# Fused feed-forward and attention kernel: the last score of each chunk and the transposes change places in TensorE's program

## The chip, the cores and the metric

The kernel runs on one core of one Trainium2 chip. The metric is the device time in microseconds (us) of one execution.

## The reference

A tensor x of 2 sequences × 1024 tokens × 128 channels goes through three residual steps: `x + 0.5·ffn(norm(x))`, `x + attention(norm(x))`, `x + 0.5·ffn(norm(x))`. The change touches attention alone:

```python
q, k, v: 16 heads of 8 channels, from norm(x) @ W_qkv_v.T @ W_qkv_u.T
scores = einsum('bhtd,bhsd->bhts', q, k) / sqrt(8)
y = einsum('bhts,bhsd->bhtd', softmax(scores), v)
x = x + y @ W_o_v.T @ W_o_u.T
```

The feed-forward (`ffn`) is a shared SwiGLU expert and 32 routed ones, one of them per token.

## The kernel before, in words

Five engines run programs of their own, tied by semaphores: TensorE (PE), VectorE (DVE), ScalarE (ACT), GpSimd (POOL) and the DMA queue of SyncE (SP). The order is `ffn(0)`, `attention()`, `ffn(1)`.

**Units and chunks.** Attention is cut into 16 units (`UNITS`). A unit u is one group of four heads and one half (512) of a sequence's queries. It walks over the 1024 keys in 8 chunks c of 128 keys (`CHUNKS`). One chunk of a unit is:

- four score matmuls, one for each head (`scores(u, c, k)`, L1182): 128 keys × 512 queries into one bank of PSUM. The contraction has 51 rows: 48 of q and k in parts, and 3 that subtract the row maximum. By `HEAD_OF_STEP` the steps k = 0, 1 use heads 2, 3, which lie in rows 64 and up of the array, and k = 2, 3 use heads 0, 1, in rows 0 and up.
- four exponentials on ACT (L674), one for each score, into `prob` (recorded as `arena`).
- `weigh(u, c)` (L1191): the probabilities times the values, four f32 matmuls beside each other in columns, recorded as eight. It waits for all four exponentials of its chunk, so PE runs `weigh(u, c - 1)` in chunk c. It adds up into bank 6 over the unit.

**Row maxima of the next unit.** Scores need the row maximum of every query, and this is computed a unit ahead, in 16 blocks: `max_scores(j, part)` (L1170), two matmuls of 128 queries × 512 keys, fills one of two PSUM pairs, `pair[j % 2]`, and DVE's `row_max(j)` (L914) reduces 128 × 1024 to a column. In every chunk two blocks stand beside the scores (`blocks_beside`): the first lies in the array's rows 0 and up, the second in rows 64 and up. A block's first matmul waits for the `row_max` of the block two before it. From chunk 4 of unit 14 on there are no blocks left.

**The ring of score banks.** The scores, the transposed output `o` and the transposed maxima `m` share three PSUM banks, in the order in which `bank_users()` lists them. Each user waits (`bank_free`) for the reader of the user three places before: for a score that is its exponential, for `m` ACT's `m_out` (L659), for `o` DVE's `store_norm`.

**Once in each unit.** The sums of the unit before leave in this order: in chunk 0 PE runs the last `weigh` of unit u-1, and ACT copies bank 6 to `oT` (`sums_out`, L691) between the third and the fourth exponential. In chunk 2 PE transposes it (`o_transpose`, L1199), and DVE normalises it (`store_norm`, a reciprocal at L921 and a product at L924). In DVE's program `store_norm` stands between the two `row_max` of chunk 2. In chunk 5 PE transposes the maxima for unit u+1 (`m_transpose`, L1205), ACT copies them (`m_out`), and SP loads them into the stacks of q. In units 14 and 15 PE also has the output projection and transposes of the next norm at the end of some chunks (the table `beside`; `out_transpose` L1216, `project_out` L1225, `next_norm` L977).

**PE's order in a chunk**, before: M stands for a `max_scores`, 0 or 1 for the block of the chunk, S for a score, W for `weigh` of the chunk before:

```
M0 S0  M0 S1  S2  W  [o or m transpose]  M1 S3  M1  [beside]
```

Of the kernel before, what the change touches and what calls it, by code (L numbers as in the profile page):

```python
# [35 lines left out]
GH = 4  # L36
# [4 lines left out]
STEPS = CHUNKS * GH  # L41
# [13 lines left out]
def max_block(s):  # L55

    low_high, pair_of_tile, tile = s % 2, s // 2 % 2, s // 4
    return 2 * low_high + pair_of_tile, tile


def blocks_beside(u, c):

    at = [MBLOCKS * (u + 1) + AHEAD + 2 * c + i for i in range(2)]
    return [j for j in at if j < MBLOCKS * UNITS]
# [3 lines left out]
O_CHUNK, M_CHUNK = 2, 5  # L68


def bank_users():

    users = [("m", 0)]
    for u in range(UNITS):
        for c in range(CHUNKS):
            users += [("score", STEPS * u + GH * c + k) for k in range(GH - 1)]
            if c == O_CHUNK and u:
                users.append(("o", u - 1))
            if c == M_CHUNK and u + 1 < UNITS:
                users.append(("m", u + 1))  # L80
            users.append(("score", STEPS * u + GH * c + GH - 1))
    return users + [("o", UNITS - 1)]


# [23 lines left out]
def at_least(eng, sem, value):  # L108

    if not isinstance(value, int) or value > 0:  # L110
        eng.wait_ge(sem, value)


def build(nc, x_in, w_qkv_v, w_qkv_ut, w_o_v, w_o_ut, gate_w, sh_gate, sh_up, sh_down, r_gate, r_up, r_down, out):
# [3 lines left out]
    with ExitStack() as ctx:  # L118
        def sb(name, shape, dt=F32):
            return ctx.enter_context(nc.sbuf_tensor(name, shape, dt))  # L120
# [51 lines left out]
        score = sb("score", [P, TILES])  # L172
# [372 lines left out]
        def _(act):  # L545
            def xnT_out(use, g, b):

                act.wait_ge(xnT_ps, use * QUADS + g + 1)
                nc.scalar.activation(xnT[:, g * BANK:(g + 1) * BANK], b, ACT.Copy).then_inc(xnT_ready, 1)
# [60 lines left out]
            def attention():  # L610
# [44 lines left out]
                def m_out(u):  # L655

                    act.wait_ge(mT_ps, u + 1)
                    at_least(act, m_loaded[(u - 1) % 2], 32 * ((u + 1) // 2))
                    nc.scalar.activation(mT[:, :], ring_bank("m", u)[0:3 * MBLOCKS, 0:P // 2].bitcast(BF16), ACT.Copy).then_inc(mT_ready, 1)  # L659

                def yT_out(g):

                    act.wait_ge(yT_ps, g + 1)
                    nc.scalar.activation(xnT[:, g * BANK:(g + 1) * BANK], bank[3], ACT.Copy).then_inc(yT_ready, 1)

                def unit(u):

                    turns_left = UNITS - u
                    for c in range(CHUNKS):
                        for k in range(GH):  # L670
                            i = c * GH + k
                            act.wait_ge(score_ps, STEPS * u + i + 1)
                            at_least(act, pv_done, CHUNKS * u + c - 1)
                            nc.scalar.activation(prob[c % 2 * GH + HEAD_OF_STEP[k]], ring_bank("score", STEPS * u + i), ACT.Exp,  # L674
                                                 scale=SCALE).then_inc(prob_ready, 1)
                            if i == 2 and u:
                                sums_out(u - 1)
                            if i == GH * M_CHUNK + 2 and turns_left > 1:
                                m_out(u + 1)

                            if turns_left == 2 and i == 28:
                                yT_out(0)
                            if turns_left == 1 and i in (0, 16):
                                yT_out({0: 1, 16: 2}[i])
                            if turns_left == 1 and i in (24, 28):
                                xnT_out(2, {24: 0, 28: 1}[i], bank[3])

                def sums_out(u):
                    act.wait_ge(pv_done, CHUNKS * (u + 1))
                    at_least(act, o_ps, u)  # L690
                    nc.scalar.activation(oT[:, :], bank[6], ACT.Copy).then_inc(oT_ready, 1)  # L691
# [5 lines left out]
                for u in range(UNITS):  # L697
                    unit(u)
# [267 lines left out]
        def _(pe):  # L966
# [146 lines left out]
            def attention():  # L1113
# [34 lines left out]
                def bank_free(kind, i):  # L1148

                    turn = TURN_OF[kind, i] - 3  # L1150
                    if turn < 0:
                        return
                    kind, i = USERS[turn]
                    if kind == "score":
                        pe.wait_ge(prob_ready, i + 1)
                    elif kind == "o":
                        pe.wait_ge(o_normed, i + 1)
                    else:
                        pe.wait_ge(mT_ready, i + 1)

                def max_scores(j, part):

                    u, (h, t) = j // MBLOCKS, max_block(j % MBLOCKS)
                    g, half, a, l = u // 2, u % 2, h // 2, h % 2
                    rows, r = slice(HALF * a, HALF * a + QK_ROWS), g % STACKS
                    if part == 0:
                        if j % (2 * MBLOCKS) == 0:
                            pe.wait_ge(stack_loaded[r], 16 * 12 * (g // STACKS + 1))
                        at_least(pe, smax_read, j - 1)
                    ins = nc.tensor.matmul(pair[j % 2][:, part * BANK:(part + 1) * BANK], q_stack[r][rows, half, l, t * P:(t + 1) * P],  # L1170
                                           k_stack[r][rows, l, part * BANK:(part + 1) * BANK], start=True, stop=True)
                    if part == 1:
                        ins.then_inc(smax_ps, 1)

                def scores(u, c, k):

                    h, r, half = HEAD_OF_STEP[k], u // 2 % STACKS, u % 2
                    a, l = h // 2, h % 2
                    rows = slice(HALF * a, HALF * a + QK_ROWS + M_ROWS)
                    i = STEPS * u + GH * c + k  # L1180
                    bank_free("score", i)
                    nc.tensor.matmul(ring_bank("score", i), k_stack[r][rows, l, c * P:(c + 1) * P],  # L1182
                                     q_stack[r][rows, half, l, :], start=True, stop=True).then_inc(score_ps, 1)

                def weigh(u, c):

                    pe.wait_ge(prob_ready, STEPS * u + GH * (c + 1))
                    if c == 0:
                        at_least(pe, oT_ready, u)
                    for h in range(GH):  # L1190
                        ins = nc.tensor.matmul(bank[6][32 * h:32 * (h + 1), :], v_grp[u // 2 % 2][:, c, h, :], prob[c % 2 * GH + h],  # L1191
                                               start=(c == 0), stop=(c == CHUNKS - 1))
                    ins.then_inc(pv_done, 1)

                def o_transpose(u):
                    pe.wait_ge(oT_ready, u + 1)
                    bank_free("o", u)
                    for t in range(4):
                        ins = nc.tensor.transpose(ring_bank("o", u)[:, t * P:(t + 1) * P], oT[:, t * P:(t + 1) * P], identf[:, :])  # L1199
                    ins.then_inc(o_ps, 1)  # L1200
# [38 lines left out]
                def unit(u):  # L1239

                    if u % 2 == 0:
                        pe.wait_ge(vgrp_ready, u // 2 + 1)
                    pe.wait_ge(m_loaded[u % 2], 32 * (u // 2 + 1))

                    for c in range(CHUNKS):
                        blocks = blocks_beside(u, c)
                        for part in range(2):
                            for j in blocks[0:1]:
                                max_scores(j, part)
                            scores(u, c, part)  # L1250
                        scores(u, c, 2)
                        if c:
                            weigh(u, c - 1)
                        elif u:
                            weigh(u - 1, CHUNKS - 1)
                        if c == O_CHUNK and u:
                            o_transpose(u - 1)
                        if c == M_CHUNK and u + 1 < UNITS:
                            m_transpose(u + 1)
                        for j in blocks[1:2]:  # L1260
                            max_scores(j, 0)
                        scores(u, c, 3)
                        for j in blocks[1:2]:
                            max_scores(j, 1)
                        for work, quad_done in beside.get((UNITS - u, c), ()):
                            work(quad_done)

# [51 lines left out]
```

## Time and profile before

| | us |
|---|---|
| median of 3 runs | 678.38 |
| lowest, highest | 676.42, 681.59 |
| the profiled execution, its own time | 678.38 |
| the profiled execution's span, first to last instruction | 676.6 |
| its mean granted clock of TensorE, share of full speed | 0.916 |

The profiled execution took the median time, and 1.8 us of it lie outside its span. Busy times of engines overlap, so they do not add up to the span. In the timeline each row has a start, a length, an engine, a line and in brackets the idle time of that engine before it, with who ended it. Rows with a count over one are merged: their length runs from the first one's start to the last one's end.

### The profile page before, as it was taken

How to read it: one execution, taken by the hardware profiler on the slowest of the kernel's cores; microseconds unless marked ns; L12 is line 12 of the kernel's file. 1: busy time of each engine (PE TensorE's matmuls, PEld its weight loads, DVE VectorE, ACT ScalarE, POOL GpSimd, SP SyncE). 2: the span in 40 equal slices, each digit the busy share in tenths (PEclk: the TensorE clock that was granted, in tenths of full speed). 3: DMA queues.
4: the chain of work that ended last, by engine and by line, in shares of the span. 5: the costliest groups of instructions: out<-in, count | busy, mean ns of one | idle time of the engine just before them, and what ended most of it. 6: DMA issues, size and time to landing. Idle time of an engine off the chain costs nothing.

```text
span 676.6 us, 11663 instructions
## 1 busy us (share of the span) xinstructions
PE 573.9 (85%) x3560; PEld 206.0 (30%) x3560; DVE 454.8 (67%) x815; ACT 376.0 (56%) x816; POOL 144.0 (21%) x228
## 2 busy tenths in 40 slices
PE   2984999824589999999999999999999968589991
PEld 2643445412121122222222222222223444434440
DVE  6542334347378999999999999999992557124442
ACT  2211344313404988888988888888888821023340
POOL 2471245513500000000000000000000004414442
PEclk9988999957755999999999999999999969879996
DMA  9995223123321000101000010000000000111114
GB/s 231 325 342 161 82 83 85 44 64 108 141 77 48 2 2 3 47 1 43 8 15 35 1 49 2 2 1 3 1 2 2 1 0 29 46 31 56 50 40 134
DMA packets 52295, 40.56 MB, mean 60 GB/s; under 512 B 4905, under 2 KB 49598, under 8 KB 52240
## 3 DMA queue, kind: packets, MB, share of 16 engines
q1 hardware_dynamic: 49168, 35.58, 17.8%
q0 software_dynamic: 3072, 4.28, 2.0%
q8 instruction: 30, 0.49, 0.3%
q14 instruction: 25, 0.20, 0.1%
HBM read 26.85 MB, written 14.88 MB: 62 GB/s over the span
## 4 chain that ended last, share of the span: by engine, by line
PE 53%; DVE 16%; issue 10%; DMA 8%; ACT 6%; SPq 2%; another core or an unknown queue 2%; POOL 2%; POOLq 0%; DVEq 0%; ACTq 0%
PE bank L1191 13%; PE pair L1170 12%; DVE rowmax L914 9%; PE pair L1061 7%; PE bank L1182 5%; PE bank L1078 4%; ACT arena L674 4%; DMA xe<-rows 3%; PE pair L1070 3%; PE pair L985 2%; POOL rows L467 1%; PE bank L1049 1%; PE bank L1199 1%; PE pair L977 1%
## 5 line engine op out<-in xcount | busy, mean ns | idle before, releaser
L914 DVE TENSOR_REDUCE rowmax<-pair 128x1 f32<-128x1024 f32 x256 | 301.7, 1219 | 29.2 <-PE pair L1170 24.4
L674 ACT ACTIVATE arena<-bank 128x512 f32<-128x512 f32 x512 | 271.5, 605 | 48.9 <-PE bank L1182 43.6
L1182 PE MATMUL bank<-q_stack,k_stack 51*128 51x512 bf16 x512 | 164.9, 388 | 4.1 <-ACT arena L674 1.2
L1170 PE MATMUL pair<-k_stack,q_stack 48*128 48x512 bf16 x512 | 153.6, 407 | 15.0 <-DMA k_stack<-k_parts 5.2
L1191 PE MATMUL bank<-arena 128*32 128x512 f32 x1024 | 137.5, 609 | 0.2 <-ACT arena L674 0.2
L474 POOL DMA_INDIRECT y<-yb,slot_token x64 | 62.9, 982 | 100.0 <-ACT yb L587 82.3
L864 DVE TENSOR_TENSOR arena<-pair,arena 128x256 f32<-128x256 f32 x64 | 27.2, 424 | 82.2 <-ACT arena L582 65.4
L1170 PEld LDWEIGHTS pair<-k_stack,q_stack 48*128 48x128 bf16 x512 | 29.6, 95 | 155.4 <-DVE rowmax L914 130.8
L1061 PE MATMUL pair<-w_exp,xeT 128*64 x128 | 69.1, 623 | 0.4 <-ACT xeT L577 0.4
L1063 PE MATMUL pair<-w_exp,xeT 128*64 128x512 f32 x128 | 69.2, 623 | 0.0
L1182 PEld LDWEIGHTS bank<-q_stack,k_stack 51*128 51x128 bf16 x512 | 39.2, 94 | 66.8 <-ACT arena L674 56.2
L501 POOL TENSOR_TENSOR mpart<-zeros,rowmax 128x16 bf16<-128x16 f32 x16 | 3.5, 222 | 248.1 <-DVE rowmax L914 248.1
L587 ACT ACTIVATE yb<-bank 128x128 f32<-128x128 f32 x64 | 17.8, 277 | 54.1 <-PE bank L1080 48.3
L467 POOL DMA_INDIRECT rows<-xn,slot_i x32 | 31.2, 974 | 74.0 <-DVE slot_i L836 65.1
L977 PE MATMUL pair<-identf,xn 128*128 128x128 f32 x48 | 11.3, 392 | 40.7 <-DVE xn L746 40.3
L1078 PE MATMUL bank<-w_exp,arena 128*64 x256 | 41.6, 285 | 0.2
L1080 PE MATMUL bank<-w_exp,arena 128*64 128x128 f32 x256 | 41.6, 286 | 0.0
L582 ACT ACTIVATE arena<-pair 128x256 f32<-128x256 f32 x64 | 24.6, 385 | 28.3 <-PE pair L1063 27.4
L1015 PE MATMUL bank<-w_sh,arena 128*128 128x128 f32 x128 | 19.0, 311 | 13.9 <-DVE xres L806 12.4
L1191 PEld LDWEIGHTS bank<-arena 128*32 128x32 f32 x1024 | 20.2, 108 | 32.0 <-issue 30.9
L1078 PEld LDWEIGHTS bank<-w_exp,arena 128*64 128x64 f32 x256 | 26.2, 136 | 9.9 <-issue 6.1
L1070 PE MATMUL pair<-identf,arena 128*128 128x128 f32 x128 | 28.0, 300 | 0.0
(135 smaller groups left out, 534.2 us busy)
## 6 DMA issues: line engine op xcount, KB each, us to landing
xe<-rows SPq DMA_DIRECT2D x64, 66.0 KB
w_exp<-in_r_gate SPq DMA_DIRECT2D x4, 1024.0 KB
w_exp<-in_r_up SPq DMA_DIRECT2D x4, 1024.0 KB
w_exp<-in_r_down SPq DMA_DIRECT2D x8, 512.0 KB
rows<-empty_row SPq DMA_DIRECT2D x1, 2112.0 KB, 11.6
rows<-empty_row SPq DMA_DIRECT2D x32, 66.0 KB
xnT<-y SPq DMA_DIRECT2D x8, 256.0 KB, 3.5
q_parts<-arena SPq DMA_DIRECT2D x12, 128.0 KB, 2.6
```

Source lines behind the costliest of these rows:

```text
L467: nc.gpsimd.indirect_dma_start(rows_dram[n], bass.IndirectOffsetOnAxis(slot_i[:, t:t + 1].bitcast(U32), 0), xn[:, t, :], None).then_inc(sc ...
L474: nc.gpsimd.indirect_dma_start(y_dram[n], bass.IndirectOffsetOnAxis(slot_token[:, r:r + 1].bitcast(U32), 0), yb[r % 4][:, :], None, bounds ...
L674: nc.scalar.activation(prob[c % 2 * GH + HEAD_OF_STEP[k]], ring_bank("score", STEPS * u + i), ACT.Exp, scale=SCALE).then_inc(prob_ready, 1)
L914: nc.vector.tensor_reduce(rowmax[u % 2][:, m:m + 1], pair[j % 2][:, :], AX_X, ALU.max).then_inc(smax_read, 1)
L1061: nc.tensor.matmul(bank[r % 2][0:PAGE, :], xeT[r % 2][:, 0:PAGE], w_exp[:, bass.ds(e, 2 * INNER)], start=True, stop=True)
L1063: nc.tensor.matmul(bank[r % 2][PAGE:P, :], xeT[r % 2][:, PAGE:P], w_exp[:, j * WROW:j * WROW + 2 * INNER], start=True, stop=True).then_inc ...
L1070: ins = nc.tensor.transpose(bank[2 + r % 2][:, c * P:(c + 1) * P], h_sb[r % 2][:, c * P:(c + 1) * P], identf[:, :])
L1078: nc.tensor.matmul(bank[(4, 7)[r % 2]][0:PAGE, 0:P], hT_sb[r % 2][:, c * P:c * P + PAGE], w_exp[:, bass.ds(e + at, P)], start=(c == 0), st ...
L1080: ins = nc.tensor.matmul(bank[(4, 7)[r % 2]][PAGE:P, 0:P], hT_sb[r % 2][:, c * P + PAGE:(c + 1) * P], w_exp[:, j * WROW + at:j * WROW + at ...
L1170: ins = nc.tensor.matmul(pair[j % 2][:, part * BANK:(part + 1) * BANK], q_stack[r][rows, half, l, t * P:(t + 1) * P], k_stack[r][rows, l, ...
L1182: nc.tensor.matmul(ring_bank("score", i), k_stack[r][rows, l, c * P:(c + 1) * P], q_stack[r][rows, half, l, :], start=True, stop=True).the ...
L1191: ins = nc.tensor.matmul(bank[6][32 * h:32 * (h + 1), :], v_grp[u // 2 % 2][:, c, h, :], prob[c % 2 * GH + h], start=(c == 0), stop=(c == ...
```

## The change

Inside a chunk the fourth score moves ahead of `weigh` and the transposes, and so does the second block of row maxima, so that each of the four scores stands beside one matmul of a block. The list of bank users follows: a transpose now takes its bank after the fourth score of its chunk. ACT's `m_out` moves two exponentials later, from behind the third of chunk 5 to behind the first of chunk 6. DVE's, POOL's and SP's programs stay as they are. PE's order in a chunk becomes:

```
M0 S0  M0 S1  M1 S2  M1 S3  W  [o or m transpose]  [beside]
```

```diff
@@ bank_users()
         for c in range(CHUNKS):
-            users += [("score", STEPS * u + GH * c + k) for k in range(GH - 1)]
+            users += [("score", STEPS * u + GH * c + k) for k in range(GH)]
             if c == O_CHUNK and u:
                 users.append(("o", u - 1))
             if c == M_CHUNK and u + 1 < UNITS:
                 users.append(("m", u + 1))
-            users.append(("score", STEPS * u + GH * c + GH - 1))
@@ ScalarE, unit(u)
-                            if i == GH * M_CHUNK + 2 and turns_left > 1:
+                            if i == GH * M_CHUNK + 4 and turns_left > 1:
                                 m_out(u + 1)
@@ TensorE, unit(u)
+                    def beside_scores(blocks, c, first):
+                        for part in range(2):
+                            for j in blocks:
+                                max_scores(j, part)
+                            scores(u, c, first + part)
+
                     for c in range(CHUNKS):
                         blocks = blocks_beside(u, c)
-                        for part in range(2):
-                            for j in blocks[0:1]:
-                                max_scores(j, part)
-                            scores(u, c, part)
-                        scores(u, c, 2)
+                        beside_scores(blocks[0:1], c, 0)
+                        beside_scores(blocks[1:2], c, 2)
                         if c:
                             weigh(u, c - 1)
                         elif u:
@@
                             o_transpose(u - 1)
                         if c == M_CHUNK and u + 1 < UNITS:
                             m_transpose(u + 1)
-                        for j in blocks[1:2]:
-                            max_scores(j, 0)
-                        scores(u, c, 3)
-                        for j in blocks[1:2]:
-                            max_scores(j, 1)
                         for work, quad_done in beside.get((UNITS - u, c), ()):
                             work(quad_done)
```

## Rows read from the trace of the kernel before

**Rows 1.** The page: span, and granted clock in 40 slices, in tenths.
```profile
span 676.6 us, 11663 instructions
...
PEclk9988999957755999999999999999999969879996
```

**Rows 2.** Ten units: length; busy PE, PEld, DVE, ACT, POOL (instructions); clock, DMA share, GB/s.
```profile
280.77:483.52 202.75, 197.99 (x1332) 44.76 (x1330) 193.43 (x181) 175.94 (x341) 13.24 (x55) 1.00 0.04 14
```

**Rows 3.** Timeline, plain chunk of unit 1: start us, length us, engine, line.
```profile
241.37 3.61 DVE L914 TENSOR_REDUCE rowmax<-pair 128x1 f32<-128x1024 f32 x3
...
241.98 0.39 PE L1170 MATMUL pair<-k_stack,q_stack 48*128 48x512 bf16 x1
...
242.63 0.09 PEld L1170 LDWEIGHTS pair<-k_stack,q_stack 48*128 48x128 bf16 x1 [0.55 <-DVE rowmax L914]
...
242.64 0.39 PE L1182 MATMUL bank<-q_stack,k_stack 51*128 51x512 bf16 x1
...
242.87 0.59 PE L1182 MATMUL bank<-q_stack,k_stack 51*128 51x512 bf16 x2
...
243.39 1.06 PE L1191 MATMUL bank<-arena 128*32 128x512 f32 x8
...
242.62 2.35 DVE L914 TENSOR_REDUCE rowmax<-pair 128x1 f32<-128x1024 f32 x2
```

**Rows 4.** Timeline, chunks 4 and 5 of unit 14, which have no row maxima.
```profile
507.92 0.61 PE L1182 MATMUL bank<-q_stack,k_stack 51*128 51x512 bf16 x3
...
508.34 2.06 ACT L674 ACTIVATE arena<-bank 128x512 f32<-128x512 f32 x4 [0.32 <-PE bank L1182]
...
509.00 0.39 PE L1182 MATMUL bank<-q_stack,k_stack 51*128 51x512 bf16 x1 [0.47 <-ACT arena L674]
509.31 1.06 PE L1191 MATMUL bank<-arena 128*32 128x512 f32 x8
510.31 0.23 PE L1205 MATMUL bank<-identb,mpart 128*128 128x128 bf16 x1
```

**Rows 5.** Timeline, chunk 2 of unit 9, the transpose of `oT` and its normalisation.
```profile
401.20 0.66 PE L1199 MATMUL bank<-identf,oT 128*128 128x128 f32 x4
...
401.89 0.26 DVE L921 RECIPROCAL rden<-bank 128x16 f32<-128x16 f32 x1
...
402.43 4.76 DVE L914 TENSOR_REDUCE rowmax<-pair 128x1 f32<-128x1024 f32 x4
...
403.19 1.06 PE L1191 MATMUL bank<-arena 128*32 128x512 f32 x8
```

**Rows 6.** Timeline of PE and ACT, chunks 0 and 1 of unit 1, where bank 6 is copied.
```profile
232.98 1.06 PE L1191 MATMUL bank<-arena 128*32 128x512 f32 x8
...
235.60 1.07 PE L1191 MATMUL bank<-arena 128*32 128x512 f32 x8
...
234.12 0.62 ACT L691 ACTIVATE oT<-bank 128x512 f32<-128x512 f32 x1
234.60 2.09 ACT L674 ACTIVATE arena<-bank 128x512 f32<-128x512 f32 x4
```

**Rows 7.** Timeline, chunks 5 and 6 of unit 0, where the maxima are transposed.
```profile
226.54 0.23 PE L1205 MATMUL bank<-identb,mpart 128*128 128x128 bf16 x1
...
226.70 0.39 PE L1170 MATMUL pair<-k_stack,q_stack 48*128 48x512 bf16 x1
...
226.81 0.27 ACT L659 ACTIVATE mT<-bank 48x128 bf16<-48x128 bf16 x1
...
228.10 1.06 PE L1191 MATMUL bank<-arena 128*32 128x512 f32 x8
```

**Rows 8.** Timeline, end of chunk 6 and chunk 7 of unit 14, with an output transpose.
```profile
513.18 0.66 PE L1216 MATMUL pair<-identf,xn 128*128 128x128 f32 x4
...
513.77 0.60 PE L1182 MATMUL bank<-q_stack,k_stack 51*128 51x512 bf16 x3
...
514.30 1.07 PE L1191 MATMUL bank<-arena 128*32 128x512 f32 x8
```

## The prediction

> **What bounds the kernel now.** Read the page first, for its span and TensorE's clock. [rows 1] give 676.6 us in 40 slices of 16.9. The clock stands at 5 to 7 tenths in slices 9 to 13, up to 220 us, and at 9 from slice 14 to slice 32, which ends at 541. The units of attention fill that second stretch, so the loops below are read at the full clock. Then the busy times by stretch: ten units take 202.75 us, so one takes 20.28, and DVE is busy for 193.43 of it, 95%, ahead of TensorE's pipelined matmuls and of ACT with 175.94 [rows 2]. That looks like a kernel bound by its row maxima. The timeline tells more. In a plain chunk [rows 3] two row maxima can follow each other at 1.14 us (2.35 for two, less the 1.21 to 1.23 of one), so a chunk could take 2.28. But three in a row take 3.61, so they start 1.20 apart: DVE waits a little once a chunk, since the block that it wants is computed only after `weigh`. A plain chunk takes 2.40.
>
> Now the same kernel where no row maxima are left [rows 4]. S3 starts at 507.92, its exponential at 508.34, and S2 of the next chunk at 509.00, after 0.47 us idle that an exponential ended: it takes the bank of that S3, three places before. `weigh` follows at 509.31 and holds TensorE until 510.31. So 1.08 (score, exponential, release) + 0.31 (score to `weigh`) + 1.00 = 2.39 us for a chunk, with DVE idle. **There are two loops of nearly one length**: one through DVE, 2.40, and one through three banks, ACT and `weigh`, 2.39. Taking DVE's away frees 0.01.
>
> **The plain chunk after the change.** S3 now stands ahead of `weigh`, and three users before it is S0 of its own chunk. Count from the chunk's first matmul: S0 at 0, its exponential ends so that S3 starts at 1.08, `weigh` at 1.39, the next chunk at 2.39. The loop is as long as before. `weigh` waits for nothing later: the exponentials of the chunk before are over by then. DVE's loop: block matmul to row maximum 0.64 (241.98 to 242.62), row maximum to row maximum 1.14, row maximum to the next block in that pair 1.26 (241.37 to 242.63), block to `weigh` 0.22 + 0.31, `weigh` 1.00 [rows 3]. That is 4.57 for two chunks, 2.28 for one, below 2.39. DVE is ahead, and the bank loop decides. S2 no longer runs alone, which saves TensorE about 0.2 us of its own work in a chunk, and this is worth nothing while it waits for an exponential. Per unit the five plain chunks took 20.28 − 2.99 − 2.62 − 2.56 = 12.11 (the three others follow) and will take 5 × 2.39 = 11.95: −0.16, times 14, is −2.2 us. This small term could be from −2.2 to 0, as the difference sits at the start of a unit, where TensorE has waits of its own that may remain.
>
> **Chunk 2, the transpose of oT.** Before, from the transpose (401.20) to the next `weigh` (403.19) are 1.99, with `weigh` ahead of it 2.99 [rows 5]. The transpose ended at 401.86 and DVE took it at 401.89, right behind a row maximum: nobody waited. After: the first row maximum of the chunk starts at 0.64 and ends at 1.86, and by DVE's unchanged order `store_norm` is next. But the transpose is now behind all four scores and `weigh`: it starts at 2.39, ends at 3.05, and DVE stands idle from 1.86 to 3.09. The second row maximum, which needs nothing but DVE, starts 0.54 later (401.89 to 402.43), at 3.63. TensorE goes on at 2.98 with the next chunk's first block, and then its second block needs that pair free: 3.63 + 1.26 = 4.89. `weigh` is at 4.89 + 0.53 = 5.42, which is 4.03 behind the 1.39 of this chunk. Against 2.99 that is +1.04, 14 times (units 1 to 14): **+14.6 us**. This is the largest term, and all three engines stand still in it.
>
> **Chunk 0, the copy of bank 6.** ACT's copy stands between the third and fourth exponential and waits for the last `weigh` of the unit before. Before, that `weigh` ran ahead of S3 and ended at 234.04 as ACT came free: the copy at 234.12, the fourth exponential at 234.60, and 2.62 from `weigh` to `weigh` [rows 6]. After: `weigh` at 1.39 ends at 2.45, copy at 2.49, fourth exponential at 2.97, first of the next chunk at 3.45. From an exponential's start to the score that takes its bank are 1.08 − 0.42 = 0.66 [rows 4], so S3 of that chunk is at 4.11 and `weigh` at 4.42: 3.03 from `weigh` to `weigh`. +0.41, 15 times: **+6.2 us**.
>
> **Chunks 5 and 6, the maxima.** Before, 226.54 to 228.10 and 1.00 ahead of it, 2.56 [rows 7]. After, the transpose adds its 0.16 (226.54 to 226.70) behind `weigh`, and by the new list S2 of chunk 6 takes the bank of `m`. ACT's copy is now behind the first exponential: 0.42 + 0.49 = 0.91 into chunk 6, ends at 1.18, S2 at 1.24, S3 0.22 later, `weigh` at 1.77 in place of 1.39. 1.00 + 0.16 + 1.77 = 2.93. +0.37, 15 times: **+5.5 us**. (ACT's step from one exponential to the next, 0.49, is 2.06 for four less 0.60, over three.) The load of the maxima that follows has over 3 us until the next unit begins and stays hidden; were it late, the first matmul of the unit would show it.
>
> **The end, units 14 and 15.** Before, an `out_transpose` ran while S3's exponential ran: `weigh` 1.00, S3 0.31, transpose 0.59, three scores and the step to `weigh` 0.53, so 2.43 [rows 8]. After, S3 comes before `weigh` and nothing is under way during the transpose: 1.00 + 0.59 + 1.39 = 2.98. This pattern stands at five places (transposes 0, 1 with projection 0, 2, projection 2, norm 0), 5 × 0.55 = 2.75; at the very last chunk the fourth exponential is early, −0.4. Sum **+2.4 us**.
>
> **The sum.** −2.2 + 14.6 + 6.2 + 5.5 + 2.4 = 26.5. If the small term is 0, 28.7. I take 27.6 for attention. The rest of the program is only later. The profiled execution took 678.4, the same as the median, so 678.4 + 27.6 = 706.0 us, 4.1% slower. Neither the bank list nor the move of `m_out` has a price of its own beyond these: with `m_out` where it was, ACT would wait for a transpose that now stands behind `weigh`.
>
> **What a rule would make of it.** In [rows 3] a block and a score start within 0.01 us of each other and each takes 0.39: they share the array. The Trainium skill says the same of it ("TensorE: Matmul & The Clock Gate", section "Packing small matmuls — row/col tiling"): matmuls whose row groups differ run at the same time. By that rule alone the change saves the 0.21 of S2 some 120 times, an estimate of −25 us. Against it stands "TensorEngine Tiling (Array Packing)", section "PSUM Bottleneck", in the Trainium skill: packing speeds up TensorE but not the emptying of PSUM, which may become the bound. The idle 0.47 us before S2 agrees with that one.
>
> **The rivals.**
> Faster: the second block is ready before `weigh`, DVE never waits for TensorE in plain chunks, and the chunk falls from 2.40 to DVE's 2.28. Over 112 chunks with blocks that is −13 us, 665. For it: DVE is 95% busy, and its short waits come from exactly the order that the change mends. It decides only if the bank loop were under 2.28 and if the transposed sums cost no more than now. Against: 2.39 was read where DVE does nothing. 5%.
> No change: the losses meet slack that I don't see and the two orders are worth the same, 678. 4%.
> The stall of chunk 2 alone: `weigh` or ACT's queue run closer together than I count, so that chunks 0 and 6 lose nothing. 14.6 + 2.4 − 2.2 = +14.8, 693. For it: these two terms are differences of 0.4 us in chains with four steps each. 14%.
> More: in the gap of some 1.4 us that chunk 3 gets on TensorE the clock falls, or explicit waits at the start of a unit add 0.3 to 0.5 in each. 15 × 0.4 on top, 712, with a falling clock over 720. In [rows 1] the clock stays full over the end of attention, where a chunk has fewer matmuls, which speaks against the fall. 7%.
>
> **Chances and range.** My forecast has 70%: 706, with its own range 700 to 711. The range takes in most of the case of 693 and the mild form of "more": 692 to 714. About what a measurement of this kernel can tell from no change is 1%. Faster by over 1%: 5%. Within 1%: 5%. Slower by over 1%: 90%.
>
> **What would show it.** Ten units of the middle take about 220 us in place of 202.75. In each, `weigh` to `weigh` is 4.0 across chunks 2 and 3, 3.0 across 0 and 1, 2.9 across 5 and 6, and 2.39 elsewhere. DVE shows 1.2 us idle before the reciprocal (L921), ended by TensorE's transpose. S3 shows a wait that an exponential (L674) ended in every plain chunk. Row maxima come in pairs with a small gap. It would be wrong if plain chunks took 2.28, if the reciprocal followed a row maximum at once, or if the clock fell below 1.00 in attention.

## The result, and the profile after

The changed kernel takes 703.55 us (median, 701.66 to 705.38), the kernel before 677.4 on the same chips. The ratio is 1.038, with a 95% interval of 1.035 to 1.042: slower by 26 us, where 27.6 were forecast. The profiled execution took 705.56 us, of which 703.8 are its span.

The page of the changed kernel answers to [rows 1]. In the slices of attention the clock is full again, so nothing of the loss is a slower TensorE. The group of row maxima has 37.9 us of idle time ahead of it where it had 29.2 before; 35.9 of them are put down to TensorE's blocks, against 24.4 before. The idle time of DVE ahead of the reciprocal comes on top, 17.2 us in 14 times; it is looked at below.

```profile
span 703.8 us, 11663 instructions
...
PEclk9995999866658999999999999999999988979996
...
L913 DVE TENSOR_REDUCE rowmax<-pair 128x1 f32<-128x1024 f32 x256 | 301.0, 1219 | 37.9 <-PE pair L1169 35.9
```

The same group on the page of the kernel before:

```profile
L914 DVE TENSOR_REDUCE rowmax<-pair 128x1 f32<-128x1024 f32 x256 | 301.7, 1219 | 29.2 <-PE pair L1170 24.4
```

Busy time in stretches, the changed kernel: ten units, then the end of attention from the fourth `weigh` of unit 14 to the last one. The columns are those of [rows 2].

```profile
280.83:500.87 220.04, 196.78 (x1332) 44.59 (x1331) 192.64 (x181) 173.71 (x342) 13.31 (x55) 1.00 0.04 14
531.65:566.75 35.10, 30.00 (x195) 10.46 (x194) 13.52 (x65) 27.11 (x54) 0.62 (x3) 1.00 0.01 2
```

The engines do the same work as in [rows 2] (DVE 192.64 against 193.43 us, ACT 173.71 against 175.94) and take 220.04 us for it in place of 202.75. A unit takes 22.00. What was added is waiting.

Where it waits is seen from one start of `weigh` to the next. These are the distances in us, read off TensorE's timeline over unit 6. Each ends at the `weigh` run in the chunk above it; the last column, 0, is the first chunk of unit 7:

```
weigh run in chunk     1     2     3     4     5     6     7     0
before               2.62  2.40  2.99  2.48  2.40  2.56  2.40  2.47
changed              3.08  2.40  4.00  2.40  2.40  2.93  2.40  2.40
```

The timeline over chunks 2 and 3 of unit 2, changed kernel, the answer to [rows 5]:

```profile
260.48 1.23 DVE L913 TENSOR_REDUCE rowmax<-pair 128x1 f32<-128x1024 f32 x1 [0.72 <-PE pair L1169]
...
261.24 1.06 PE L1190 MATMUL bank<-arena 128*32 128x512 f32 x8
262.23 0.66 PE L1198 MATMUL bank<-identf,oT 128*128 128x128 f32 x4
...
262.93 0.26 DVE L920 RECIPROCAL rden<-bank 128x16 f32<-128x16 f32 x1 [1.23 <-PE bank L1198]
...
263.43 8.20 DVE L913 TENSOR_REDUCE rowmax<-pair 128x1 f32<-128x1024 f32 x7
264.70 0.39 PE L1169 MATMUL pair<-k_stack,q_stack 48*128 48x512 bf16 x1 [1.27 <-DVE rowmax L913]
...
265.23 1.06 PE L1190 MATMUL bank<-arena 128*32 128x512 f32 x8
```

DVE is idle for 1.23 us ahead of the reciprocal. In [rows 5] the reciprocal followed the transpose's end at once, behind a row maximum. The delayed row maximum starts at 263.43, and TensorE then stands still for 1.27 us until the pair of its next block is free. From `weigh` at 261.24 to `weigh` at 265.23 are 3.99 us. After the stall DVE runs seven row maxima without a gap: it has catching up to do.

A plain chunk of the changed kernel, the answer to [rows 3]:

```profile
266.23 0.39 PE L1181 MATMUL bank<-q_stack,k_stack 51*128 51x512 bf16 x1
...
266.66 2.06 ACT L673 ACTIVATE arena<-bank 128x512 f32<-128x512 f32 x4 [0.45 <-PE bank L1181]
266.96 0.39 PE L1169 MATMUL pair<-k_stack,q_stack 48*128 48x512 bf16 x1
...
267.18 0.38 PE L1169 MATMUL pair<-k_stack,q_stack 48*128 48x512 bf16 x1
...
267.31 0.09 PEld L1181 LDWEIGHTS bank<-q_stack,k_stack 51*128 51x128 bf16 x1 [0.25 <-ACT arena L673]
267.31 0.39 PE L1181 MATMUL bank<-q_stack,k_stack 51*128 51x512 bf16 x1
...
267.63 1.06 PE L1190 MATMUL bank<-arena 128*32 128x512 f32 x8
```

The chunk's S0 is at 266.23, its exponential at 266.66. The second matmul of the second block goes at 267.18, but the fourth score, which could go beside it, only at 267.31, which is 1.08 after S0. Its weight load (PEld) waited until then, and an exponential ended the wait. `weigh` follows at 267.63. That is the bank loop: 1.08 + 0.32 + 1.00 = 2.40.

### The profile page after: what moved, and what is told of

It reads as the page before. It is cut to its first block, busy times and chain, and to the rows that moved or that the text cites. A ratio compares the mean times of both kernels' runs of the same rounds, so it can differ in the third digit from the quotient of the medians.

```text
span 703.8 us, 11663 instructions
## 1 busy us (share of the span) xinstructions
PE 572.7 (81%) x3560; PEld 205.5 (29%) x3560; DVE 453.7 (64%) x815; ACT 373.3 (53%) x816; POOL 144.4 (21%) x228
## 4 chain that ended last, share of the span: by engine, by line
PE 55%; DVE 17%; issue 11%; DMA 6%; ACT 4%; POOL 2%; SPq 2%; another core or an unknown queue 2%; ACTq 0%; POOLq 0%; DVEq 0%
PE bank L1190 15%; DVE rowmax L913 10%; PE pair L1169 10%; PE pair L1060 7%; PE bank L1181 7%; PE bank L1077 4%; PE pair L1069 3%; ACT arena L673 2%; DMA xe<-rows 2%; PE pair L984 1%; PE bank L1048 1%; POOL rows L466 1%; PE bank L1198 1%; PE pair L976 1%
## 5 line engine op out<-in xcount | busy, mean ns | idle before, releaser
L913 DVE TENSOR_REDUCE rowmax<-pair 128x1 f32<-128x1024 f32 x256 | 301.0, 1219 | 37.9 <-PE pair L1169 35.9
L1169 PE MATMUL pair<-k_stack,q_stack 48*128 48x512 bf16 x512 | 162.3, 406 | 31.6 <-DVE rowmax L913 22.4
L1169 PEld LDWEIGHTS pair<-k_stack,q_stack 48*128 48x128 bf16 x512 | 33.0, 95 | 173.7 <-DVE rowmax L913 141.8
L1181 PEld LDWEIGHTS bank<-q_stack,k_stack 51*128 51x128 bf16 x512 | 35.2, 94 | 67.8 <-ACT arena L673 53.5
L1077 PEld LDWEIGHTS bank<-w_exp,arena 128*64 128x64 f32 x256 | 26.2, 136 | 10.5 <-issue 7.1
```

Of the source, the lines that this page charges most:

```text
L913: nc.vector.tensor_reduce(rowmax[u % 2][:, m:m + 1], pair[j % 2][:, :], AX_X, ALU.max).then_inc(smax_read, 1)
L1077: nc.tensor.matmul(bank[(4, 7)[r % 2]][0:PAGE, 0:P], hT_sb[r % 2][:, c * P:c * P + PAGE], w_exp[:, bass.ds(e + at, P)], start=(c == 0), st ...
```

## The experiments

All times stand beside the kernel before, timed on the same chip: 677.7 us for e1 to e4, 678.2 for e5 to e8.

**e1: the normalisation behind both row maxima.**

```diff
@@ VectorE, unit(u), on the changed kernel
-                        if c == O_CHUNK and 0 < u < UNITS - 1:
-                            store_norm(u - 1)
                         for j in blocks[1:2]:
                             row_max(j)
+                        if c == O_CHUNK and 0 < u < UNITS - 1:
+                            store_norm(u - 1)
```

> The changed kernel, with DVE's store_norm behind the second row maximum of chunk 2 in place of between the two. Stall theory (DVE stands idle for a transpose that TensorE now reaches behind all four scores and weigh): weigh to weigh over chunks 2 and 3 falls from 4.00 to 2.99 us, a unit from 22.00 to 20.95, and the time by 14 x 1.04 = 14.6 us, to about 689. DVE's idle time before the reciprocal (1.23 us each) goes below 0.1. Rival (the paired order itself costs the time, by contention of two matmuls in the array or in PSUM): the unit stays at 22.0 and the time at about 703.6, and the wait only changes its place.

Measured: 690.81 us, ratio 1.019 (1.017 to 1.022), against 1.038 for the changed kernel. Busy time of ten units in e1, in the columns of [rows 2]:

```profile
278.21:488.05 209.84, 200.01 (x1331) 46.20 (x1330) 193.48 (x181) 172.62 (x342) 13.24 (x55) 1.00 0.05 15
```

DVE's timeline in e1, chunks 1 and 2 of unit 2:

```profile
258.87 2.36 DVE L913 TENSOR_REDUCE rowmax<-pair 128x1 f32<-128x1024 f32 x2 [0.72 <-PE pair L1169]
261.32 0.26 DVE L920 RECIPROCAL rden<-bank 128x16 f32<-128x16 f32 x1
261.61 0.29 DVE L923 TENSOR_TENSOR xn<-bank,rden 128x128 f32<-128x128 f32 x1
```

The reciprocal has no idle time ahead of it any more, and a unit takes 20.98 in place of 22.00. `weigh` to `weigh` across chunks 2 and 3 is 2.98. Attention takes 14.3 us less than in the changed kernel's trace, where 14.6 were expected; of the whole time, by the medians, 13 us come back. TensorE's program is that of the changed kernel, so the paired order does not cost this term. Its meeting with DVE's order does.

**e2, e3, e4: the three other terms, one at a time.**

```diff
@@ e2: ScalarE, unit(u), on the changed kernel
-                            if i == 2 and u:
+                            if i == 3 and u:
                                 sums_out(u - 1)
@@ e3: ScalarE, unit(u), on the changed kernel
-                            if i == GH * M_CHUNK + 4 and turns_left > 1:
+                            if i == GH * M_CHUNK + 3 and turns_left > 1:
                                 m_out(u + 1)
@@ e4: TensorE, unit(u), on the changed kernel (bank_users() follows)
                         beside_scores(blocks[0:1], c, 0)
-                        beside_scores(blocks[1:2], c, 2)
+                        if blocks:
+                            beside_scores(blocks[1:2], c, 2)
+                        else:
+                            scores(u, c, 2)
...
                             m_transpose(u + 1)
+                        if not blocks:
+                            scores(u, c, 3)
```

> The changed kernel, with ACT's copy of bank 6 behind the fourth exponential of chunk 0 in place of behind the third. Theory (the fourth exponential queues behind a copy that waits for weigh, and the next chunk's fourth score waits for ACT to catch up): weigh to weigh over chunks 0 and 1 falls from 3.08 to about 2.58, 15 times 0.5 = 7 us less, about 696.5. Rival (the 3.08 comes from explicit waits of TensorE at the start of a unit): it stays near 3.08 and the time at 703.6.

> The changed kernel, with ACT's copy of the maxima directly ahead of chunk 6's first exponential in place of behind it. Theory: the copy ends 0.5 us earlier, the third score of chunk 6 no longer waits for it, and weigh to weigh over chunks 5 and 6 falls from 2.93 to 2.56: 15 x 0.37 = 5.5 us less, about 698. Rival (the transpose behind weigh costs this by itself): no gain, or a loss where ACT waits for the transpose, 703 to 706.

> The changed kernel, with the old order (fourth score behind weigh and the transposes) in the chunks that have no row maxima, chunk 4 of unit 14 to the end. Theory (projection and output transposes no longer run while the fourth exponential runs): the 35.1 us from the fourth weigh of unit 14 to the last one fall to 32.3, time about 700.8. Rival (the last units are late for ACT or DVE reasons): 703.6.

Measured: e2 699.45 us, ratio 1.032 (1.030 to 1.035); e3 701.61 us, 1.037 (1.034 to 1.040); e4 702.89 us, 1.039 (1.036 to 1.042). Busy times of ten units in e2 and then in e3, and of the end of attention in e4, from three traces:

```profile
278.45:493.56 215.11, 195.22 (x1332) 42.97 (x1331) 192.72 (x181) 173.69 (x342) 13.31 (x55) 1.00 0.04 15
```

```profile
277.59:493.89 216.30, 196.54 (x1332) 43.74 (x1331) 192.70 (x181) 173.87 (x342) 13.25 (x55) 1.00 0.04 14
```

```profile
528.35:561.17 32.82, 30.18 (x195) 10.99 (x195) 13.66 (x66) 27.94 (x56) 1.10 (x5) 1.00 0.01 2
```

In attention each does what was expected. Ten units fall from 220.04 to 215.11 in e2 (0.49 each; `weigh` to `weigh` over chunks 0 and 1 is 2.59) and to 216.30 in e3 (0.37 each; 2.56 over chunks 5 and 6). The end falls from 35.10 to 32.82 in e4, 2.3 where 2.8 were expected. But this stretch begins at a `weigh` that the edit itself moved: the third score is now followed by `weigh` at once, and that `weigh` comes 1.53 us after the one before it in place of 2.40. Counted from the `weigh` before, the end falls from 37.49 to 34.35, by 3.1 us. In the kernel before it takes 34.58.

```profile
526.82:561.17 34.35, 31.71 (x207) 11.27 (x206) 15.19 (x67) 29.03 (x58) 1.10 (x5) 1.00 0.01 2
```

The changed kernel:

```profile
529.26:566.75 37.49, 31.92 (x208) 10.84 (x206) 15.19 (x67) 29.06 (x57) 1.10 (x5) 1.00 0.01 1
```

In the whole time less of it arrives: e2 is 4 us under the changed kernel where 7 were expected, e3 is 2 under where 5.5 were, e4 is 1 under where 2.8 were. The intervals of e3 and e4 overlap that of the changed kernel. So the claims of e3 and e4 rest on their traces, and e2's interval ends just where the changed kernel's begins.

The trace of e3 shows where such a difference can lie. Busy time from the last `weigh` to the end of the span, the changed kernel and then e3:

```profile
566.75:703.80 137.05, 103.06 (x671) 54.78 (x670) 55.12 (x177) 35.39 (x111) 47.07 (x48) 0.88 0.16 48
```

```profile
559.03:699.10 140.07, 106.71 (x670) 56.33 (x670) 55.08 (x177) 34.96 (x111) 46.96 (x48) 0.85 0.16 47
```

The same feed-forward takes 3.0 us more, at a mean granted clock of 0.85 in place of 0.88. In e2's trace this last part takes 138.9 us, 1.9 more, at 0.88, so the clock is not the whole of it. These are single traces, and the part ahead of attention, where no edit has acted yet, differs as much between them: 221.2 us in the changed kernel, 219.1 in e3, 218.7 in e4. Whether the edits have a hand in it is not shown.

**e5: all four edits together.** The paired order stays, and each of its four costs is taken out.

> The paired order with all four edits of e1 to e4 together. Theory (nothing in the pairing costs time by itself, and nothing in it gains more than the 0.01 us between the two loops): plain chunks 2.39 to 2.40, chunks 2, 0 and 5 at 2.99, 2.58 and 2.56, a unit 20.1 to 20.2 against 20.28 before. 703.6 - 14.6 - 7 - 5.5 - 2.8 = 673.7, within 0.6% of the kernel before or just under it. Rival (pairing gains, and the four stalls hid it): plain chunks 2.28, a unit of 19.5, 665. Rival (pairing itself costs): 680 or more.

Measured: 675.62 us against 678.24, ratio 0.996 (0.994 to 0.998): a little faster than the kernel before, and 4% faster than the changed one. Ten units and the end of attention in e5:

```profile
276.21:477.52 201.31, 198.49 (x1331) 43.85 (x1330) 193.45 (x181) 172.85 (x342) 13.29 (x55) 1.00 0.05 16
504.57:536.68 32.11, 30.04 (x196) 11.00 (x195) 13.59 (x66) 27.93 (x56) 1.10 (x5) 1.00 0.01 2
```

A unit takes 20.13 against 20.28. Its eight distances are 2.59, 2.40, 2.99, 2.40, 2.40, 2.56, 2.40, 2.40. So pairing every score with a block is worth 0.15 us in a unit once nothing is in its way. That is what the 2.48 (in every second unit) and the 2.47 of the table above had over 2.40, and 0.03 of chunk 0. It is not the 0.2 us a chunk that TensorE saves. In attention as a whole e5's trace is 2.9 us under the kernel before (315.5 against 318.4): 2.0 lie ahead of the chunks without row maxima. The other 0.9 is theirs, nearly all of it the `weigh` that comes early where the order switches back. e5 also differs from the kernel before in DVE's and ACT's order; e8 below, which does not, shows the same plain chunks.

**e6 and e7: half exponentials, in the changed kernel and in the one before.** This tests the claim of two loops: the exponential lies in one of them and not in the other. Each exponential covers 256 of its 512 columns; the other half of the softmax is left out, so the output is wrong and only the time is of use.

```diff
@@ ScalarE, unit(u)
-                            nc.scalar.activation(prob[c % 2 * GH + HEAD_OF_STEP[k]], ring_bank("score", STEPS * u + i), ACT.Exp,
+                            nc.scalar.activation(prob[c % 2 * GH + HEAD_OF_STEP[k]][:, 0:QW // 2],
+                                                 ring_bank("score", STEPS * u + i)[:, 0:QW // 2], ACT.Exp,
                                                  scale=SCALE).then_inc(prob_ready, 1)
```

> The changed kernel with each exponential over 256 of its 512 columns (the other half of the softmax is left out), so that the step from a score to the score that takes its bank shrinks by about 0.2 to 0.27 us. Two-loop theory: the bank loop falls from 2.39 to about 2.15, and the plain chunk goes to DVE's 2.28 on the mean; chunk 2 keeps its 4.0. A unit about 20.5 to 20.7, time about 681 to 684. Rival (TensorE's own work or DVE sets the plain chunk at 2.40): plain chunks stay at 2.40, and only chunk 0 gets shorter, 696 or more.

> The kernel before with the same halved exponentials. Two-loop theory: its plain chunk is held at 2.40 by the loop through DVE, which has no exponential in it, so the row-maximum chunks gain little: a unit from 20.28 to 19.8 to 20.1 (what was ACT's in chunks 0 and 3), time 670 to 674. Rival (ACT holds the kernel before as well): the unit falls by over 1 us and the time below 662.

Measured: e6 685.63 us, ratio 1.010 (1.007 to 1.014); e7 671.63 us, 0.989 (0.986 to 0.993). Ten units in e6 and in e7:

```profile
277.18:484.44 207.26, 186.93 (x1331) 42.13 (x1330) 190.50 (x181) 109.72 (x341) 13.28 (x55) 1.00 0.05 15
```

```profile
275.44:474.45 199.01, 192.64 (x1331) 44.66 (x1330) 192.46 (x181) 113.36 (x341) 13.22 (x55) 1.00 0.05 16
```

The same edit takes 1.28 us off a unit of the changed kernel (22.00 to 20.73) and 0.37 off one of the kernel before (20.28 to 19.90). In e6 the plain chunks (columns 2, 4, 5, 7 and 0 of the table) take 2.19, 2.26, 2.32, 2.19 and 2.40, on the mean 2.27 in place of 2.40, which is DVE's 2.28. Across chunks 2 and 3 it still takes 4.00, as the stall of the normalisation has no exponential in it. A rival in which TensorE's own work or DVE's set the changed kernel's plain chunk would have left it at 2.40. In e7 ACT's 113 us of 199 leave it far from busy, and the unit hardly moves: before, DVE's loop stands right behind the bank loop. The five plain distances of a unit are 12.18 together in e7 and 12.11 in the kernel before, so they gain nothing. What gets shorter is the distance across chunks 2 and 3 (2.99 to 2.77) and the one across 0 and 1 (2.62 to 2.38). Both times hit or nearly hit: e7 lies in its expected 670 to 674, e6 is 1.6 us over its 684.

**e8: the second block ahead of `weigh`, and nothing else.**

```diff
@@ TensorE, unit(u), on the kernel before
+                        for j in blocks[1:2]:
+                            max_scores(j, 0)
                         scores(u, c, 2)
+                        for j in blocks[1:2]:
+                            max_scores(j, 1)
                         if c:
                             weigh(u, c - 1)
...
-                        for j in blocks[1:2]:
-                            max_scores(j, 0)
                         scores(u, c, 3)
-                        for j in blocks[1:2]:
-                            max_scores(j, 1)
```

> The kernel before with one thing changed: the second block of row maxima stands beside the third score, ahead of weigh, while the fourth score, the bank order and ACT's program stay as before. Theory (the stall of chunk 2 comes from the second block moving ahead of weigh and the transpose, not from the fourth score): plain chunks 2.39 to 2.40, chunk 2 at 4.0, chunks 0 and 5 as before (2.6, 2.56). A unit about 21.2 to 21.3, time about 692. Rival (pairing a score with every block gains time as long as the fourth score stays behind weigh): 665 to 677. Rival (the fourth score's place makes the stall): 677.

Measured: 689.90 us, ratio 1.017 (1.015 to 1.020), 2 us under the expected 692 and far from both rivals. Chunk 2 of unit 2 in e8:

```profile
258.81 1.23 DVE L914 TENSOR_REDUCE rowmax<-pair 128x1 f32<-128x1024 f32 x1 [0.24 <-PE pair L1170]
...
259.34 1.07 PE L1191 MATMUL bank<-arena 128*32 128x512 f32 x8
260.34 0.66 PE L1199 MATMUL bank<-identf,oT 128*128 128x128 f32 x4
...
261.03 0.26 DVE L921 RECIPROCAL rden<-bank 128x16 f32<-128x16 f32 x1 [1.00 <-PE bank L1199]
...
262.80 0.39 PE L1170 MATMUL pair<-k_stack,q_stack 48*128 48x512 bf16 x1 [0.74 <-DVE rowmax L914]
```

The distances, in the table's order, are 2.59, 2.39, 3.99, 2.39, 2.41, 2.56, 2.41 and 2.39. So half of the change, the one that looks like the gain, brings the whole stall of chunk 2 and none of the other terms. The terms of chunks 0 and 5 come only with the fourth score's new place and with what goes with it, the bank order and the move of `m_out`.

What the block moves is DVE and not the transpose. The transpose starts 1.00 us behind `weigh` in all three kernels: here, in the changed one (262.23 behind 261.24) and before, in unit 9, where `weigh` starts at 400.20 and the transpose at 401.20. Ahead of the reciprocal the kernel before has these two row maxima:

```profile
399.44 2.36 DVE L914 TENSOR_REDUCE rowmax<-pair 128x1 f32<-128x1024 f32 x2 [0.27 <-PE pair L1170]
```

The first of them belongs to chunk 1's second block, which TensorE computed only behind that chunk's `weigh`. So the row maximum of chunk 2's first block starts at 400.58, 0.38 after `weigh`, and ends just as the transpose does. With the second block ahead of `weigh` DVE has that row maximum behind it, starts the next 0.53 ahead of `weigh` in e8 and 0.76 in the changed kernel, and is done 1.00 and 1.23 us before it can have the transposed sums.

## Why the prediction was right

The sum, term by term, in us. The measured column is taken from the starts of `weigh` in the two traces, from the third one of unit 0 (220.66 before, 221.19 after) to the last (539.10 and 566.75).

| | forecast | measured |
|---|---|---|
| chunk 2, 14 times | +14.6 (1.04 each) | +14.2 (1.01 each) |
| chunk 0, 15 times | +6.2 (0.41 each) | +6.6 (0.46 each, 0.17 in unit 15) |
| chunks 5 and 6, 15 times | +5.5 | +5.6 (0.37 each) |
| plain chunks | −2.2 | −1.6 (five of them 12.00 a unit, not 11.95) |
| end of attention | +2.4 | +2.4 |
| attention | +26.5, taken as +27.6 | +27.1 |

- **Two loops of one length.** Plain chunks took 2.40 us, as said, and not the 2.28 of the faster rival. e6 shows the bank loop: a shorter exponential gives a mean of 2.27 at once. e7 shows the other one: there it gives nothing in the plain chunks.
- **The stall of chunk 2.** The place, its releaser and 1.23 us of idle time are as forecast. The forecast's reason, a transpose that is now behind all four scores and `weigh`, is only the smaller part: counted from the chunk's first matmul (unit 9) the transpose starts at 2.40 in place of 1.97, while DVE's row maximum starts at 0.64 in place of 1.35. The forecast had counted both places for the changed kernel, so its sum holds. e1 takes it out by DVE's order alone, e8 brings it with the block alone. The step between reciprocal and row maximum was counted as 0.54 and is 0.50 when nothing runs ahead of it, which makes 4.00 of 4.03.
- **Chunk 0** was sized low: forecast 3.03, measured 3.08. In the changed kernel's unit 1 `weigh` starts at 233.72, the copy at 234.85, the fourth exponential at 235.35, the next chunk's first at 235.82, its fourth score at 236.48 and `weigh` at 236.80: 1.13 and 0.50 over the copy, where 1.10 and 0.48 were counted. e2 confirms the queue behind the copy as its cause.
- **Chunks 5 and 6** came out at 2.93, as forecast, and e3 gives back all of the added 0.37.
- **The end of attention.** The forecast term was right in its size. e4 gives back 3.1 us in the trace, the term and a little more, and its time does not resolve it.
- **The choice between 26.5 and 28.7** was one between two readings of a small term. The lower reading was the better one, with 27.1 in the traces. The 26.2 of the medians has an interval of about 24 to 28 and cannot tell them apart.
- **The rules.** That matmuls in different row groups run together, as the Trainium skill says ("TensorE: Matmul & The Clock Gate", section "Packing small matmuls — row/col tiling"), is seen after the change as before: block and score start 0.01 us apart. By this rule alone the time would have fallen. "TensorEngine Tiling (Array Packing)" of the Trainium skill says in "PSUM Bottleneck" that packing does not speed up the emptying of PSUM. For the plain chunks e6, where only the emptying got shorter, agrees: 2.27 on the mean in place of 2.40. The loss itself is another matter: its 14.2 and 6.6 us come from the fixed orders of DVE and ACT.

One sign of the forecast did not show: DVE's row maxima in pairs with a small gap everywhere. After the stall DVE runs seven in a row, since it is behind.

## What to carry to other kernels

Packing two matmuls into one slot gained nothing here in chunks where the next matmul waited for a bank. Write down every closed chain through the banks, with its length, before and after, and read it where the other engines are idle. When work is moved on one engine, walk over the fixed orders of the others: one instruction of DVE that stood between two others cost 1.0 us in each of 14 units here, because the work ahead of it on DVE came earlier and its input did not.

## What the runs showed of the hardware

The part after attention, which no edit touches, took between 136.7 us (e5) and 140.1 us (e3) in ten traces. In e3 its mean granted clock was 0.85, in the changed kernel 0.88, in e2 with 138.9 us also 0.88. The part ahead of attention took between 218.7 us (e4) and 221.2 us (the changed kernel). Each difference is as much as the smaller of the terms above, which is why e2 to e4 were read from stretches of the trace and not from the whole time alone. Each kernel has one trace, and whether the moment at which the last part begins sets its clock or its length was not tried.
